# Four stored copies of the sampling places, later loads of the first experts' weights, and the last normalisation on ScalarE

## What was changed

Four things change. The places are stored four times and each spread becomes four DMAs of 30 partitions, each from its own copy. The weights of the first two experts are issued after later spreads of the last batch. A second table (`DRAIN`) orders the last common run of B and R. And at the end ScalarE computes x * rstd + (-mean * rstd), with the shift made by GpSimd, in place of VectorE's normalisation.

```diff
+COPIES = 4
-    loc_out=16,                    frs=1
+    loc_out=16 * COPIES,           frs=3
+DRAIN = (
+    "R B B B R R R R R B B B R R B B R B B R B R B B R R B B B B B B R B B B B R B B B B B "
+    "B B B"
+).split()
-    loc_dram = nc.dram_tensor("places", (96, T), f32).ap()
+    loc_dram = nc.dram_tensor("places", (COPIES, 96, T), f32).ap()
...
-                sp.dma_start(loc_dram, loc).then_inc(sem["loc_out"], 16)
+                for c in range(COPIES):
+                    sp.dma_start(loc_dram[c, :, :], loc).then_inc(sem["loc_out"], 16)
...
-                    sp.dma_start(nhat[NEAR[n]][:, :, :].rearrange("p h t -> p (h t)"),
-                                 loc_dram[row:row + XH // 2, :].rearrange("h t -> (h t)")
-                                 .partition_broadcast(S2)).then_inc(sem[f"near_in{NEAR[n]}"], 16)
+                    for c in range(COPIES):
+                        at = slice(c * S2 // COPIES, (c + 1) * S2 // COPIES)
+                        sp.dma_start(nhat[NEAR[n]][at, :, :].rearrange("p h t -> p (h t)"),
+                                     loc_dram[c, row:row + XH // 2, :]
+                                     .rearrange("h t -> (h t)").partition_broadcast(S2 // COPIES))\
+                            .then_inc(sem[f"near_in{NEAR[n]}"], 16)
...
             sp.wait_ge(sem["x1"], B * PER["x1"])
+            spread(B - 1, range(4, 9))
             load_weights(0, 0)
-            spread(B - 1, range(4, 7))
+            spread(B - 1, range(9, 10))
             load_weights(1, 1)
-            spread(B - 1, range(7, 10))
             stores(B - 1)
...
-            run(B=stage_b(B - 1), R=stage_r(B - 2))
+            run(DRAIN, B=stage_b(B - 1), R=stage_r(B - 2))      # on every engine
...
+            for i in range(B):                                  # ScalarE, after the experts
+                act.wait_ge(sem["frs"], total("frs", i, PER["frs"]))
+                for c in range(NC):
+                    nc.scalar.activation(fo[i][:, c, :], fx[i][:, c, :], ACT.Identity,
+                                         bias=fshift[i][:, c:c + 1], scale=frs[i][:, c:c + 1])\
+                        .then_inc(sem["fo"], 1)
...
             for i in range(B):                                  # VectorE
                 add_norm(i)
-                if i:
-                    finish(i - 1)
-            finish(B - 1)
...
             def norm_d(i):                                      # GpSimd
                 pool.wait_ge(sem["fvar"], total("fvar", i, 4))
+                pool.tensor_scalar(fshift[i][:, :], fmv[i][:, :, 0], -1.0, None, ALU.mult)\
+                    .then_inc(sem["frs"], 1)
                 rsqrt(frs[i][:, :], fve[i][:, :], [2], "frs")
+                pool.wait_ge(sem["frs"], total("frs", i, 2))
+                pool.tensor_tensor(fshift[i][:, :], fshift[i][:, :], frs[i][:, :], ALU.mult)\
+                    .then_inc(sem["frs"], 1)
```

More of the change, by code:

```diff
@@ L84 @@
     orr=1, on=1, var1=4, rstd1=1, x1=2,
-    ctx_in=16, mask_in=16, length=4, loc=8, loc_out=16, near=2 * NK, nhat=2 * NK, prod=5,
+    ctx_in=16, mask_in=16, length=4, loc=8, loc_out=16 * COPIES, near=2 * NK, nhat=2 * NK, prod=5,
     scr=4, scr_last=1, scs=2, sexp=1, att=3, av=1, av0=1, actx=2, var2=4, rstd2=1, x2=2, rmax=1,
@@ L92 @@
     be_in1=32, xe_in0=16, xe_in1=16, meta=7, ye=6, y_add=16 * NT,
-    fvar=4, frs=1, fo=2,
+    fvar=4, frs=3, fo=2,
 )
 for j in range(3):
-    PER[f"near_in{j}"] = 16 * NEAR.count(j)
+    PER[f"near_in{j}"] = 16 * COPIES * NEAR.count(j)
 for j in range(B):
@@ L125, with order, run @@
 ).split()
-def order(names):
+DRAIN = (
+    "R B B B R R R R R B B B R R B B R B B R B R B B R R B B B B B B R B B B B R B B B B B "
+    "B B B"
+).split()
+def order(names, table=ORDER):
     ahead = {name: iter(SEGMENTS[name]) for name in names}
-    return [(name, next(ahead[name])) for name in ORDER if name in names]
-def run(**stages):
+    return [(name, next(ahead[name])) for name in table if name in names]
+def run(table=ORDER, **stages):
     ahead = {name: next(stages[name]) for name in stages}
-    for name, segment in order(list(stages)):
+    for name, segment in order(list(stages), table):
         if name in stages and ahead[name] == segment:
@@ L423, in decoder_layer @@
         frs = [keep(f"frs{j}", [P, NC]) for j in range(B)]
+        fshift = [keep(f"fshift{j}", [P, NC]) for j in range(B)]
         fo = [keep(f"fo{j}", [P, NC, D]) for j in range(B)]
@@ L494, in spread @@
                     if n == 0:
-                        sp.wait_ge(sem["loc_out"], total("loc_out", i, 16))
+                        sp.wait_ge(sem["loc_out"], total("loc_out", i, PER["loc_out"]))
                     user = [m for m in range(n) if NEAR[m] == NEAR[n]]
@@ L1175, in distances @@
                     act.wait_ge(sem[f"near_in{b}"],
-                                total(f"near_in{b}", i, 16 * NEAR[:n + 1].count(b)))
+                                total(f"near_in{b}", i, 16 * COPIES * NEAR[:n + 1].count(b)))
                     act.activation(nhat[b][:, :, :], nhat[b][:, :, :], ACT.Abs,
@@ L1271, in _ @@
             run(A2=stage_a2(B - 1), B=stage_b(B - 2), R=stage_r(B - 3), L=stage_l(B - 1))
-            run(B=stage_b(B - 1), R=stage_r(B - 2))
+            run(DRAIN, B=stage_b(B - 1), R=stage_r(B - 2))
             split_w2(0, 0, 0)
@@ L1749, in add_norm @@
                 end(("fvar",))
[L1751 to L1754, removed]
             dve.wait_ge(first_in, FIRST)
```

## What the kernel has to compute

```python
off   = Qp @ Woff.T + boff                            # 16 heads x 5 places per token
loc_x = mod(ref + off + arange(Q), sign_lens)         # a place in the 120 context rows
ix    = ((loc_x / (key_len - 1) * 2 - 1 + 1) * key_len - 1) / 2
x0 = floor(ix); dx = ix - x0
sk = 0.5 * ((1 - dx) * K[x0] + dx * K[x0 + 1])        # the same for the values: sv
ctx = softmax(Q . sk / sqrt(HD)) . sv
...
h = relu(expert_in @ w1[e] + b1[e]); expert_out = h @ w2[e] + b2[e]
y = sum over 2 experts of gate * expert_out
out = layernorm(x2 + y)                               # (x - m) / sqrt(v + 1e-5)
```

## The kernel as it stood

| | us |
|---|---|
| times of three runs | 1401.82 (median), 1410.77, 1394.66 |
| the profiled execution, its own time | 1410.42 |
| its span | 1408.6 |
| busy: PE / DVE / ACT / POOL | 1140.1 / 950.7 / 734.0 / 395.2 |
| 80 spreads (nhat<-places), 960 KB each, median from issue to landing | 6.9 |
| 16 loads of experts' weights, 1024 KB each | 10.0 |
| 8 stores of the places, 96 KB each | 1.7 |
| share of the chain that ended last: PE / DVE / DMA | 53% / 21% / 6% |

### Profiler output for the unedited kernel

The page is one execution under the profiler, slowest core; times in us unless marked ns, Lnnn a source line. Parts: engine busy times, 40 slices in busy tenths (PEclk is TensorE's granted clock), DMA queues, the critical chain, the costliest instruction groups (busy, mean ns, idle before and its releaser), DMA issues.

```text
span 1408.6 us, 23518 instructions
## 1 busy us (share of the span) xinstructions
PE 1140.1 (81%) x8471; PEld 954.4 (68%) x8478; DVE 950.7 (67%) x2060; ACT 734.0 (52%) x961; POOL 395.2 (28%) x307
## 2 busy tenths in 40 slices
PE   5787889899799789879878979975342999999991
PEld 3676777677587677767667767643222899999991
DVE  5665865886987778789788787534142666666654
ACT  1323276676766856758666676565540333333330
POOL 4403203323512511711431351121121022222223
PEclk9899899999999999999999999986555999999996
DMA  8000173273363445237326235435812044444424
GB/s 340 31 1 1 29 171 78 58 160 82 94 144 69 109 108 121 72 93 161 83 51 155 68 95 123 109 88 143 253 28 73 5 110 110 110 108 109 110 28 134
DMA packets 46098, 141.35 MB, mean 100 GB/s; under 512 B 8893, under 2 KB 26278, under 8 KB 33449
## 3 DMA queue, kind: packets, MB, share of 16 engines
q1 hardware_dynamic: 36536, 122.26, 33.9%
q0 software_dynamic: 9456, 17.71, 5.8%
HBM read 117.26 MB, written 22.87 MB: 99 GB/s over the span
## 4 chain that ended last, share of the span: by engine, by line
PE 53%; DVE 21%; issue 9%; ACT 7%; DMA 6%; POOL 3%; SPq 1%; DVEq 0%; POOLq 0%; ACTq 0%
PE bank L607 48%; PE bank L610 4%; DMA nhat<-places 4%; DVE acc L1366 4%; DVE actx L1591 2%; DVE Ta L1379 1%; ACT nhat L1177 1%; DVE y L1325 1%; POOL XT L1856 1%; ACT nhat L1183 1%; DVE Tb L1379 1%; DMA msw<-in_msw 1%; DVE o L1471 1%; ACT gs L1060 1%; POOL XT L1859 1%
## 5 line engine op out<-in xcount | busy, mean ns | idle before, releaser
L1366 DVE SCALAR_TENSOR_TENSOR acc<-vpad,msw,acc 128x256 f32<-128x256 f32 x472 | 211.6, 510 | 3.5
L1177 ACT ACTIVATE nhat<-nhat,minus_place 120x2048 f32<-120x2048 f32 x80 | 159.8, 1997 | 27.3 <-DMA nhat<-places 27.3
L1183 ACT ACTIVATE nhat<-nhat 120x2048 f32<-120x2048 f32 x80 | 152.9, 1911 | 1.1
L1935 POOL DMA_INDIRECT y_rows<-ye,yrow_i x48 | 77.3, 1611 | 224.9 <-DVE ye L1740 216.8
L607 PE MATMUL bank<-w_part,hT_part 128*128 128x256 f32 x1152 | 140.1, 283 | 0.0
L607 PE MATMUL bank<-xeT_part,w_part 128*128 128x512 f32 (+1 forms) x768 | 137.8, 341 | 1.5 <-DVE xeT_part L1690 1.5
L607 PEld LDWEIGHTS bank<-w_part,hT_part 128*128 128x128 f32 x1152 | 138.7, 192 | 0.0
L607 PEld LDWEIGHTS bank<-xeT_part,w_part 128*128 128x128 f32 x768 | 120.1, 192 | 18.7 <-issue 1.9
L1060 ACT ACTIVATE W<-bank 128x512 f32<-128x512 f32 x144 | 83.6, 597 | 78.7 <-PE bank L607 72.6
L607 PE MATMUL bank<-nhat,tab 120*32 120x256 f32 x1280 | 94.4, 418 | 35.9 <-ACT gs L1060 30.5
L1885 POOL TENSOR_TENSOR prod<-gs,Qs 128x512 f32<-128x512 f32 x40 | 53.1, 1327 | 242.0 <-ACT gs L1060 241.6
(11 more groups left out here) (265 smaller groups left out, 2528.7 us busy)
## 6 DMA issues: line engine op xcount, KB each, us to landing
nhat<-places SPq DMA_DIRECT2D x80, 960.0 KB, 6.9
w<-in_w SPq DMA_DIRECT2D x16, 1024.0 KB, 10.0
expert_in<-gs POOLq DMA_DIRECT2D x6, 1056.0 KB, 13.0
xe<-expert_in SPq DMA_DIRECT2D x8, 792.0 KB, 6.1
xT<-in_xT SPq DMA_DIRECT2D x8, 256.0 KB, 2.9
o<-in_xT SPq DMA_DIRECT2D x8, 256.0 KB, 2.8
x_tok<-in_x_tok SPq DMA_DIRECT2D x8, 256.0 KB, 2.7
y_rows<-x SPq DMA_DIRECT2D x8, 256.0 KB, 2.7
```

The lines of the kernel that those rows point to most:

```text
L1177: act.activation(nhat[b][:, :, :], nhat[b][:, :, :], ACT.Abs, bias=away[0:S2, 0:1]).then_inc(sem["near"], 1)
L1183: act.activation(nhat[NEAR[n]][:, :, :], nhat[NEAR[n]][:, :, :], ACT.Relu, scale=-1.0, bias=1.0).then_inc(sem["nhat"], 1)
L1366: ins = dve.scalar_tensor_tensor(dst, src, w, dst, ALU.mult, ALU.add)
L1935: pool.indirect_dma_start(out=y_dram, out_offset=bass.IndirectOffsetOnAxis(ap=yrow_i[j][:, t:t + 1], axis=0), in_=ye[j][:, t, :], in_offse ...
```

## Forecast, written ahead of the run

Up to 930 us TensorE and its hand-overs bound the kernel; the change acts in drain and tail. Terms 7 + 2 - 1 + 1 + 4 = 13 us take 1401.8 to 1389 us, range 1376 to 1404.

## Measured

Faster: a run takes 0.81% less time than it did.

The changed kernel takes 1392.15 us (median of 20 executions; 1388.38 to 1403.14) against 1403.83 us of the kernel before, measured again beside it (20 executions, 1394.66 to 1411.15). The ratio is 0.9919, 95% interval 0.9901 to 0.9937: 0.8% faster, some 11.7 us by the medians.

A forecast was written before the change was run, and what follows sets the result against it.

The forecast's parts named there:

- The weights' loads: Drain: loads moved behind spreads 8 and 9 leave the middle landings about 6.6 us each; 10.8 us less on paper, counted 7.
- Four copies of the places: Drain's opening spreads: quicker reads give perhaps 2 us; three more store issues and a later landing take 1 back.
- The new order: Drain: the new order of the last common run of B and R is worth about 1 us.
- The tail: After the experts: normalising leaves VectorE, GpSimd may pace batches at about 1.4 us, not 1.99; some 4 us over eight batches.
- Steady batches: Steady batches before the drain: in the likeliest case nothing moves.
- The way to the other side: Drain and some steady batches: four descriptor lists land say 2 us later than one; about 1410 us; over 1% slower given 0.09.

## Afterwards

### Why the prediction was nearly right, and which terms were off

The forecast was 1389 us from 1401.8, 13 us less; measured were 1392.15 us and 11.7 us less than 1403.83 (ratio 0.9919, interval 0.9901 to 0.9937). Of the 3.2 us between the forecast and the measured time, 2.0 are the kernel before, whose median of three executions lay under that of twenty. A gain of 0.8% is just inside the 1% line, which had been given 0.46 against 0.45 for more; and the stated range, 1376 to 1404, held the kernel before as well, so the terms say more than the total. The main cause is the moved loads of the first experts' weights: alone they make the kernel 0.9942 of before (0.9919 to 0.9965), and taken back out of the changed kernel they leave it at 0.9974 (0.9946 to 1.0002).

- **The weights' loads, 7 us forecast.** The mechanism was right: 2 MB of weights stood in front of spreads (the transfers that bring the places to 120 partitions) for which ScalarE waits, with the DMA engines at a share of 1.00, and these waits lay on the chain that ended last. The move alone shortens the stretch from a fixed point late in the last batch's gates to the attention's last product from 136.5 to 129.3 us. But the way to 7 was wrong. The prediction took 10.8 us from the landings and cut them to 7 because ScalarE's own work was close behind, and said that behind spreads 8 and 9 the loads would leave 6.6 us to each wait. The first expert's load is issued behind spread 8, and so in front of spread 9, the last one: its landing went from 6.58 to 9.15 us with the move alone. That 2.6 us, not ScalarE, is what was missing from the 10.4 that the two middle landings gave (11.04 and 12.93 us became 6.69 and 6.88). The page "DMA: Bandwidth & Descriptors" of the Trainium skill says, under "Queues, rings and completion order", that each DMA engine takes descriptors in ring order; by that rule, what counts is what has been issued ahead, and both the landings of 11 to 13 us before and the one of 9.15 us after fit it.
- **Four copies of the places, +2 for quicker reads and -1 for more issues.** The first term was a guess that no row stood behind, and it failed. With only spreads in flight, they went at 203 GB/s from four copies and at 205 from one, both at a DMA share of 0.94. The kernel with everything but the copies ran at 0.9908 (0.9879 to 0.9936), not slower than the changed one. What the copies do is delay the issues: SyncE spends 0.3 to 0.4 us on each of the four stores and on each of the four issues of a spread (twelve until the third spread is out), and ScalarE's wait for spreads over the run is 22.9 us with four and 15.2 with one. From the fixed point to the last product that is 1.1 us (127.0 us with one copy, 128.2 with four), so the net of +1 came out as about -1; the times do not resolve it. The same page of the Trainium skill advises, under "Rules for kernel authors", against splitting one transfer into two over disjoint halves of the partitions, since they share the same engines; that these four quarters brought no rate agrees with it.
- **The new order, 1 us.** Mis-sized: from the fixed point to the last product 3.2 us alone by the trace, and 4.6 us when the weights are out of the way. The prediction looked at small steps that were rearranged and missed the large one: the last batch's first transpose, `x1T`, stood behind TensorE's matmuls on the last spread of the batch before, and they waited for a landing. With the transpose in front, the places are stored 1.9 us sooner, and this holds over all traces (55.4 to 55.9 us up to the store with the old order, 52.3 to 53.7 with the new one). The rest, in the loop of spreads, is 1.3 us in one pair of traces and 2.8 in the other. Which of the moved steps gives it was not tried, and since sixteen matmuls on the changed kernel's chain take 1.10 us at a granted clock of 1.00 and 1.98 at 0.50, about a microsecond of it can be the clock of a single execution. The time with the order alone (0.9995, interval 0.9965 to 1.0025) does not resolve any of it.
- **The tail, 4 us.** Measured 3.3: from the first read of the sums to the end, 23.9 us became 20.7, and it was 23.7 with VectorE's normalisation put back. The step a batch is 1.34 us in place of 1.99, close to the forecast of 1.4, though VectorE paces it and not GpSimd. But the prediction took it over eight batches, and only six steps shrink: the first one held no normalisation before (1.35 us), and the last two batches were normalised at the very end. Six steps at 0.65 give 3.9; the last batch then takes longer through GpSimd and ScalarE, 2.55 us in place of 1.75 from VectorE's last variance (`fve`) to the end of the last `fo`, which gives 0.8 back.
- **Steady batches, nothing forecast.** No stretch there was shown to move. The fixed point late in the last batch lies at 904.98 us before and 902.82 after. The four kernels with four copies have it at 902.8 to 908.4 us, the four with one at 895.7 to 905.0; with one trace each these overlap, and a small cost of the added issues there is not excluded.

The sum of what was measured: the drain 8.3 us (7.2 for the weights and 3.2 for the order make 10.4; some 0.9 of it overlaps, since the kernel with one copy has 9.5; and the copies cost 1.1) and the tail 3.3. Against the forecast the copies were 2.1 us too high and the tail 0.7; the order, with the overlap taken off it, was 1.3 too low and the weights 0.2. That is the 1.3 us between 13 and 11.7: a hit by terms that partly cancelled, and to that extent luck. The way to the other side, landings 2 us later by four descriptor lists, did not come: the last spread of the batch before, with nothing in front of it, took 6.75 us from first issue to last landing as four DMAs (936.98 to 943.73 us in the changed kernel with the old order put back), against 6.39 us as one DMA in the kernel before. That is 0.4 us, not 2.

### What to carry to other kernels

A prefetch is only free when nothing urgent is issued behind it in the same queue: follow each landing that the drain waits for, and list what was issued ahead of it, also for the very last transfer, which has no work of others to hide it. When a table interleaves two stages in order on every engine, look for the first instruction of the younger stage and ask which wait of the older one stands in front of it. A change with several parts is judged by stretches between fixed points in the traces: here kernels alike in a stretch agreed to about a microsecond, with the granted clock read beside it, where whole times scatter by several.

### What the runs showed of the hardware

- Reading the same 8 KB of DRAM for 120 partitions costs no more than reading four separate copies of it for 30 each: 205 against 203 GB/s, at a DMA share of 0.94 in both. It is slow all the same: in the changed kernel the same engines moved the weights at 412 to 430 GB/s (1009.2 to 1013 us) and the last spread at 217 (1015 to 1019 us). Why, the runs do not show.
- Most of what differed between the eight profiled executions without a known cause lay in the steady part. The fixed point at its end fell at 895.7 to 908.4 us, although no kernel changed a dependence there but for the number of copies. Behind it, kernels alike in a stretch agreed more closely: 128.2 and 128.6 us from that point to the attention's last product, and 20.7, 20.9, 21.2 and 20.7 from the first read of the sums to the end. No kernel was profiled twice, so the scatter of a single kernel's stretches is not measured.
- The first expert's 96 matmuls took 17.0 to 19.3 us, by how long TensorE's granted clock stayed at 0.50 (1.2 GHz), where it had been for more than 20 us before them. Where it had just risen to 1.00 (2.4 GHz) when they started they took 17.0 to 17.2 us (four kernels, the changed one among them); where it rose some 3 us after their start, 18.5 and 18.6; where it rose more than 4 us after, 19.0 and 19.3 (the kernel before and the one with the old order put back). In all of them TensorE had had a pause of about 17 us before, then twelve matmuls of 2.8 us in total at 0.50. The stretch from the experts' start to the first read of the sums follows: 292.5 to 292.7, then 293.8 and 294.1, then 294.7 and 294.9 us. The groups follow no part of the change, so up to 2 us of a single execution come and go there.
